# Second cross-attention: value matmuls of even and odd key tiles in two column halves of TensorE, four in a row

**Trace summary.** The page is one execution under the profiler, slowest core; times in us unless marked ns, Lnnn a source line. Parts: engine busy times, 40 slices in busy tenths (PEclk is TensorE's granted clock), DMA queues, the critical chain, the costliest instruction groups (busy, mean ns, idle before and its releaser), DMA issues.

```text
span 2121.8 us, 20784 instructions
## 1 busy us (share of the span) xinstructions
PE 1837.0 (87%) x6864; PEld 890.2 (42%) x6864; DVE 1215.1 (57%) x2599; ACT 889.2 (42%) x1719; POOL 409.3 (19%) x298
## 2 busy tenths in 40 slices
PE   7999989985666766678899868999989999979997
PEld 3466644431333333334444333333333333345885
DVE  1377746686788788885653734544542444333555
ACT  0177720115777677773111232444412444414552
POOL 1000020015676677652100100000000000003000
PEclk9999999996999899999999988999999999989999
DMA  7133210005544354431200111112100111310001
GB/s 283 30 76 76 61 80 0 0 28 130 96 101 104 80 100 104 100 85 30 110 0 1 64 30 31 34 45 73 38 19 1 45 45 34 131 40 1 1 1 40
DMA packets 209337, 124.48 MB, mean 59 GB/s; under 512 B 192848, under 2 KB 192976, under 8 KB 206416
## 3 DMA queue, kind: packets, MB, share of 16 engines
q1 hardware_dynamic: 208944, 118.97, 22.0%
q10 hardware_dynamic: 288, 4.19, 0.6%
HBM read 43.43 MB, written 2.10 MB: 21 GB/s over the span
## 4 chain that ended last, share of the span: by engine, by line
PE 64%; DVE 15%; issue 6%; POOL 5%; DMA 4%; ACT 4%; SPq 2%; POOLq 0%; DVEq 0%; ACTq 0%
PE psum L509 33%; PE psum L791 11%; PE psum L783 5%; PE psum L566 4%; POOL qa_rt L1622 3%; PE psum L765 3%; DMA qa_words<-qa_r 2%; ACT qa_r L1396 2%; PE psum L546 2%; DVE qa_mx L1057 2%; PE psum L555 2%; PE psum L618 1%; PE psum L665 1%; DVE x_tok L919 1%; DVE qa_mx L1051 1%
## 5 line engine op out<-in xcount | busy, mean ns | idle before, releaser
L1396 ACT ACTIVATE qa_r<-psum,qa_nb,qa_sq 128x1024 uint8<-128x1024 f32 (+1 forms) x299 | 320.3, 1076 | 128.1 <-DVE qa_nb L1064 127.6
L1206 DVE TENSOR_REDUCE ca_mx<-psum 128x1 f32<-128x512 f32 x256 | 173.1, 689 | 202.3 <-PE psum L765 202.3
L618 PE MATMUL psum<-qa_ka,qa_qa 96*128 96x512 bf16 x512 | 167.8, 417 | 133.3 <-ACT qa_r L1396 115.3
L1622 POOL CAST qa_rt<-qa_words 128x2048 bf16<-128x2048 uint8 x128 | 242.1, 1891 | 146.8 <-DMA qa_words<-qa_r 119.0
L791 PE MATMUL psum<-ca_e,ca_v 128*64 128x512 f32 x512 | 261.6, 613 | 0.0
L1532 ACT ACTIVATE ca_e<-psum 128x512 f32<-128x512 f32 x256 | 149.4, 597 | 231.9 <-PE psum L783 230.4
L1051 DVE TENSOR_REDUCE qa_mx<-psum 128x1 f32<-128x1024 f32 x128 | 156.1, 1220 | 16.5 <-PE psum L618 16.3
L1658 POOL TENSOR_TENSOR me_wgl<-me_wg,me_wgh 128x2048 fp32r<-128x2048 f32 x2 | 9.0, 4506 | 716.2 <-ACT me_wgh L1554 716.2
L655 PE MATMUL psum<-qa_rt,qa_v 128*32 128x256 bf16 x1024 | 144.6, 289 | 0.0
L783 PE MATMUL psum<-ca_qs,ca_ks 99*128 99x512 f32 x256 | 124.4, 487 | 2.3 <-ACT ca_e L1532 1.6
L618 PEld LDWEIGHTS psum<-qa_ka,qa_qa 96*128 96x128 bf16 x512 | 31.9, 100 | 223.6 <-ACT qa_r L1396 168.4
(11 more groups left out here) (242 smaller groups left out, 3052.7 us busy)
## 6 DMA issues: line engine op xcount, KB each, us to landing
ca_ks<-ca_kp SPq DMA_DIRECT2D x96, 128.0 KB, 2.3
ca_qs<-ca_qp SPq DMA_DIRECT2D x96, 64.0 KB, 2.0
sa_qs<-sa_high SPq DMA_DIRECT2D x32, 128.0 KB, 2.3
sa_ks<-sa_high SPq DMA_DIRECT2D x32, 128.0 KB, 2.3
qa_ctx<-in_ctx SPq DMA_DIRECT2D x1, 4096.0 KB, 13.8
ca_ctx<-in_ctx SPq DMA_DIRECT2D x2, 2048.0 KB, 10.4
me_w<-in_me_w SPq DMA_DIRECT2D x2, 2048.0 KB, 8.9
x_feat<-in_x_feat SPq DMA_DIRECT2D x2, 1024.0 KB, 7.9
```

The source lines that it names most:

```text
L618: return mm(bank(b), qa_qa[0:3 * HD, h % 2, t, :], qa_ka[0:3 * HD, h % 2, k * 4:k * 4 + 4, :].rearrange("p a b -> p (a b)"), start=True, s ...
L1206: v.tensor_reduce(ca_mx[:, i // 2, i % 2:i % 2 + 1], bank(n % 2), AX_X, ALU.max).then_inc(ca_max, 1)
L1396: return s.activation(qa_r[:, n % 3, key:key + keys], scores, ACT.Exp, bias=qa_nb[:, h % 2, t:t + 1], scale=qa_sq[:, t, h:h + 1], accum_ou ...
L1622: g.tensor_copy(qa_rt[:, p % 3, :, n % 2 * P:(n % 2 + 1) * P].rearrange("p (b j) q -> p b j q", j=2), qa_words[:, n % 3, :, :].bitcast(U8) ...
```

**Starting point.**

- median of 3 runs: 2128.28 us (2122.81 to 2129.34)
- the profiled execution: its time, its span: 2123.75 us, 2121.8 us
- busy TensorE, VectorE, ScalarE, GpSimd: 87%, 57%, 42%, 19% of the span
- mean granted TensorE clock: 0.954 of full speed
- chain of work that ended last, share of the span: TensorE 64%, VectorE 15%, issue 6%, DMA 4%, ScalarE 4%
- from 1352 to 1415 us: TensorE, VectorE, ScalarE busy: 63.0, 31.7, 27.0 us of 63

**Computes.**

```python
def _L1_xattn_ref(hidden_states, memory_tokens, memory_mask, norm_w, wq, wk, wv, wo, wg):
    ...
    x = rmsnorm(hidden_states, norm_w)
    q = (x @ wq.T).reshape(B, L, NH, HD)
    k = (memory_tokens @ wk.T).reshape(B, M, NH, HD)
    v = (memory_tokens @ wv.T).reshape(B, M, NH, HD)
    attn = jnp.einsum('blhd,bmhd->bhlm', q, k) * scale
    attn = jnp.where(memory_mask[:, None, None, :], attn, -jnp.inf)
    attn = jax.nn.softmax(attn, axis=-1)
    attn = jnp.nan_to_num(attn, nan=0.0)
    out = jnp.einsum('bhlm,bmhd->blhd', attn, v).reshape(B, L, C)
    out = out @ wo.T
    gate = jax.nn.sigmoid(x @ wg.T)
    return gate * out
```

**Change tried.** The values of a unit are issued as two blocks of four matmuls, the second block in the unit that follows. Even key tiles write PSUM partitions 0 to 63 and odd ones 64 to 127 of the same bank. Each half keeps its own partial sum; ScalarE copies four pieces instead of two, and `ca_group` adds the halves. Eight buffers for the exponentials instead of four, and the two more tiles for the odd half, take their room from `ca_kp` and `ca_qp`, which have one buffer instead of two. The projections stand at other steps, and so does the division. The loads for the last sublayer wait for the last values.

```diff
-        ca_kp = at("ca_kp", WB + 16, [P, 2, 2, CTX], F32R)
-        ca_qp = at("ca_qp", WB + 32, [P, 2, 2, SEQ], F32R)
+        ca_kp = at("ca_kp", WB + 16, [P, 2, CTX], F32R)
+        ca_qp = at("ca_qp", WB + 32, [P, 2, SEQ], F32R)
-        ca_e = at("ca_e", R + 32, [P, 4, 512])
+        ca_e_lo = at("ca_e_lo", R + 32, [P, 4, 512])
+        ca_e_hi = at("ca_e_hi", WB + 24, [P, 4, 512])
+        ca_os_odd = at("ca_os_odd", WB + 36, [P, 512])
+        ca_zs_odd = at("ca_zs_odd", WB + 38, [P, 512])
-        CA_PROJ = {(0, 2): 0, (0, 6): 1, (1, 2): 2}
+        CA_PROJ = {(0, 6): 0, (1, 1): 1, (1, 4): 2}
+        def ca_e(n):
+            return (ca_e_lo if n % 8 < 4 else ca_e_hi)[:, n % 4, :]
...
+            sp.wait_ge(ca_pv, CE * UNITS)
             load(me_wd[:, :, :], "me_wd", me_load)
...
-            def ca_values(u, k):
-                n, h = u * CE + k, u % HEADS
-                if k == 0 and u >= 2:
-                    pe.wait_ge(ca_oz, 2 * (u - 1))
-                pe.wait_ge(ca_exp, n + 1)
-                mm(bank(4 + u % 2)[0:2 * HD, :], ca_v[:, k, h // 2, h % 2 * HD:h % 2 * HD + 2 * HD],
-                   ca_e[:, n % 4, :], start=(k == 0), stop=(k == KB - 1)).then_inc(ca_pv, 1)
+            def ca_values(u, half):
+                h = u % HEADS
+                if half == 0 and u >= 2:
+                    pe.wait_ge(ca_oz, 4 * (u - 1))
+                for k in range(half * 4, half * 4 + 4):
+                    n, rows = u * CE + k, slice(k % 2 * 2 * HD, (k % 2 + 1) * 2 * HD)
+                    pe.wait_ge(ca_exp, n + 1)
+                    mm(bank(4 + u % 2)[rows, :], ca_v[:, k, h // 2, h % 2 * HD:h % 2 * HD + 2 * HD],
+                       ca_e(n), start=(k < 2), stop=(k >= KB - 2)).then_inc(ca_pv, 1)
...
-                    for i in range(CE + 2):
-                        if i < CE:
-                            ca_scores_t(u, i)
-                            if u + 2 < UNITS:
-                                ca_scores(u + 2, i)
-                            if (h % 4, i) in CA_PROJ and u // 4 + 1 < UNITS // 4:
-                                ca_project(3 * (u // 4 + 1) + CA_PROJ[h % 4, i])
-                        if i >= 2:
-                            ca_values(u, i - 2)
+                    for i in range(CE):
+                        ca_scores_t(u, i)
+                        if u + 2 < UNITS:
+                            ca_scores(u + 2, i)
+                        if (h % 4, i) in CA_PROJ and u // 4 + 1 < UNITS // 4:
+                            ca_project(3 * (u // 4 + 1) + CA_PROJ[h % 4, i])
+                        if i == 1 and h > 0:
+                            ca_values(u - 1, 1)
                         if i == 3 and u + 1 < UNITS:
                             ca_turn_m(u + 1)
+                        if i == 5:
+                            ca_values(u, 0)
+                ca_values(u, 1)
...
             def ca_group(g, piece):
-                dve.wait_ge(ca_oz, 8 * (g + 1))
+                dve.wait_ge(ca_oz, 16 * (g + 1))
...
-                step(v.tensor_scalar(ca_rz[:, 0:P], ca_zs[:, o], 1.0e-30, None, ALU.max))
+                v.tensor_tensor(ca_rz[:, 2 * P:3 * P], ca_os[:, o], ca_os_odd[:, o], ALU.add)
+                step(v.scalar_tensor_tensor(ca_rz[:, 0:P], ca_zs[:, o], 1.0e-30, ca_zs_odd[:, o], ALU.max, ALU.add))
                 step(v.reciprocal(ca_rz[:, P:2 * P], ca_rz[:, 0:P]))
-                v.tensor_tensor(ca_of[:, g % FT, o], ca_os[:, o], ca_rz[:, P:2 * P], ALU.mult).then_inc(ca_grp, 1)
+                v.tensor_tensor(ca_of[:, g % FT, o], ca_rz[:, 2 * P:3 * P], ca_rz[:, P:2 * P], ALU.mult
+                                ).then_inc(ca_grp, 1)
...
-                        if h % 4 == 0 and h > 0 and i % 2 == 1:
-                            ca_group(u // 4 - 1, i // 2)
+                        if h % 4 == 1 and h > 1 and i < 4:
+                            ca_group(u // 4 - 1, i)
...
             def ca_split_high(j):
-                if g >= 2 and part == 0:
+                if g >= 1 and part == 0:
                     for q in ca_stack:
-                        act.wait_ge(q, 96 * (g - 1))
+                        act.wait_ge(q, 96 * g)
...
-            def ca_out(u):
+            def ca_out(u, odd):
...
-                s.copy(ca_os[r, :], o[a:a + HD, :]).then_inc(ca_oz, 1)
-                s.copy(ca_zs[r, :], o[HD - a:2 * HD - a, :]).then_inc(ca_oz, 1)
+                even = odd * 2 * HD
+                s.copy((ca_os, ca_os_odd)[odd][r, :], o[even + a:even + a + HD, :]).then_inc(ca_oz, 1)
+                s.copy((ca_zs, ca_zs_odd)[odd][r, :], o[even + HD - a:even + 2 * HD - a, :]).then_inc(ca_oz, 1)
...
-                        if n >= 4:
-                            act.wait_ge(ca_pv, n - 3)
+                        if n >= 8:
+                            act.wait_ge(ca_pv, n - 7)
...
-                        if k == 1 and h > 0:
-                            ca_out(u - 1)
+                        if k in (4, 6) and h > 0:
+                            ca_out(u - 1, k // 6)
...
-                        if k == 4 and u + 1 < UNITS:
+                        if k == 3 and u + 1 < UNITS:
                             copy_mrow(u + 1)
```

More of the change, by code:

```diff
@@ L478, in _ @@
                     o = slice(i * HD, (i + 1) * HD)
-                    sp.dma_start(ca_ks[o, j, :].bitcast(F32), ca_kp[r, g % 2, kpart, :].bitcast(F32)).then_inc(ca_stack[j], 16)
-                    sp.dma_start(ca_qs[o, j, :].bitcast(F32), ca_qp[r, g % 2, qpart, :].bitcast(F32)).then_inc(ca_stack[j], 16)
+                    sp.dma_start(ca_ks[o, j, :].bitcast(F32), ca_kp[r, kpart, :].bitcast(F32)).then_inc(ca_stack[j], 16)
+                    sp.dma_start(ca_qs[o, j, :].bitcast(F32), ca_qp[r, qpart, :].bitcast(F32)).then_inc(ca_stack[j], 16)
             for q in ca_stack:
@@ L1226, in ca_split_low @@
                     o = slice(part * 512, (part + 1) * 512)
-                    v.tensor_tensor(ca_kp[:, g % 2, 1, o], bank(7), ca_kp[:, g % 2, 0, o].bitcast(F32), ALU.subtract
+                    v.tensor_tensor(ca_kp[:, 1, o], bank(7), ca_kp[:, 0, o].bitcast(F32), ALU.subtract
                                     ).then_inc(ca_low, 1)
                 else:
-                    v.scalar_tensor_tensor(ca_qp[:, g % 2, 1, :], bank(7), SCALE, ca_qp[:, g % 2, 0, :].bitcast(F32),
+                    v.scalar_tensor_tensor(ca_qp[:, 1, :], bank(7), SCALE, ca_qp[:, 0, :].bitcast(F32),
                                            ALU.mult, ALU.subtract).then_inc(ca_low, 1)
@@ L1489, in ca_split_high @@
                 act.wait_ge(ca_proj, j + 1)
-                if g >= 2 and part == 0:
+                if g >= 1 and part == 0:
                     for q in ca_stack:
-                        act.wait_ge(q, 96 * (g - 1))
+                        act.wait_ge(q, 96 * g)
                 if part < 2:
-                    s.copy(ca_kp[:, g % 2, 0, part * 512:(part + 1) * 512], bank(7)).then_inc(ca_high, 1)
+                    s.copy(ca_kp[:, 0, part * 512:(part + 1) * 512], bank(7)).then_inc(ca_high, 1)
                 else:
-                    s.mul(ca_qp[:, g % 2, 0, :], bank(7), SCALE).then_inc(ca_high, 1)
+                    s.mul(ca_qp[:, 0, :], bank(7), SCALE).then_inc(ca_high, 1)
             def copy_mrow(u):
@@ L1507, in ca_out @@
                     act.wait_ge(ca_grp, u)
-                o = bank(4 + u % 2)
-                a = h % 2 * HD
-                s.copy(ca_os[r, :], o[a:a + HD, :]).then_inc(ca_oz, 1)
-                s.copy(ca_zs[r, :], o[HD - a:2 * HD - a, :]).then_inc(ca_oz, 1)
+                o, a = bank(4 + u % 2), h % 2 * HD
+                even = odd * 2 * HD
+                s.copy((ca_os, ca_os_odd)[odd][r, :], o[even + a:even + a + HD, :]).then_inc(ca_oz, 1)
+                s.copy((ca_zs, ca_zs_odd)[odd][r, :], o[even + HD - a:even + 2 * HD - a, :]).then_inc(ca_oz, 1)
             for j in range(3):
@@ L1529, in _ @@
                         act.wait_ge(ca_st, n + 1)
-                        if n >= 4:
-                            act.wait_ge(ca_pv, n - 3)
-                        s.activation(ca_e[:, n % 4, :], bank(2 + n % 2), ACT.Exp).then_inc(ca_exp, 1)
-                        if k == 1 and h > 0:
-                            ca_out(u - 1)
+                        if n >= 8:
+                            act.wait_ge(ca_pv, n - 7)
+                        s.activation(ca_e(n), bank(2 + n % 2), ACT.Exp).then_inc(ca_exp, 1)
+                        if k in (4, 6) and h > 0:
+                            ca_out(u - 1, k // 6)
                         if (h % 4, k) in CA_PROJ and u // 4 + 1 < UNITS // 4:
                             ca_split_high(3 * (u // 4 + 1) + CA_PROJ[h % 4, k])
-                        if k == 4 and u + 1 < UNITS:
+                        if k == 3 and u + 1 < UNITS:
                             copy_mrow(u + 1)
-                ca_out(u)
+                for odd in range(2):
+                    ca_out(u, odd)
             act_std(act, 5)
```

**Estimate beforehand.** TensorE was taken as the bound in the second cross-attention. Values -87 us, late stacking DMAs +21, batch ends +5, maxima and longer group work +5 gave -56 us net: 2072 us, range 2042 to 2116.

**After the run.** The edit saved 2.3% of the run time.

| | before | after |
|---|---|---|
| median | 2126.14 us (4 runs) | 2077.14 us (4 runs, 2074.2 to 2080.2) |
| ratio, 95% interval | | 0.9768 [0.9747, 0.9788] |
| the profiled execution's span | 2121.8 us | 2072.5 us |
| busy TensorE, VectorE, ScalarE | 87%, 57%, 42% | 84%, 59%, 45% |
| TensorE busy, idle, of the span | 1837.0, 284.8 us | 1730.8, 341.7 us |

The account below looks back on a forecast made before the run.

Parts of the forecast that it names:

- the forecast saving of the values: Second cross-attention: a head's value matmuls go from 7.7 to 5.0 us, saving 2.7 us, over 32 heads 87 us.
- The two passes of one matmul share a half, so they can't overlap: Value matmuls: four take 5 slots of 0.43 us, up to 2.7 us if weight loads delay the partner; 2.5 us taken.
- The stacking DMAs come 3 us late in each of seven groups, 21 us: After a group's last projection, moved to step 4: 7 us of path against some 4 us of TensorE work left.
- ScalarE's two more copies a unit, counted only at the batch ends: Two more copies were counted only at each batch's end, with four more additions, within 5 us in all.
- Batch ends, 5 us in all: Each batch's end gets two more copies and four more additions, costing 5 us in all.
- VectorE's maxima and the longer division, 5 us: Faster TensorE steps meet VectorE's 0.69 us maximum, so scores wait; some 5 us for those and the longer group work.
- If the halves did not overlap, 2142 us: Strongest opposite case: a block takes 3.6 us, 17 us saved in all against 31 us given back, about 2142 us.
- the forecast's 31 us: Total given back over the kernel: 21 us late stacking, 5 us batch ends, 5 us maxima and longer group work.

**Why the prediction was right, and which of its steps were wrong.**

The forecast was 2072 us in a range of 2042 to 2116, and 2077.14 us was measured. The direction and the main cause were right: value matmuls of neighbouring key tiles that write different column halves stream at the same time. With the same blocks of four but one column half per block, a block took 3.58 us instead of 1.87 and the kernel 2164.17 us. The overlap is thus worth 87 us, and without it the change would have been a loss of 36 us against the kernel before. The Trainium skill, in "TensorE: Matmul & The Clock Gate" under "Measured speedup vs the span model", has 2.38 times for three column tiles of 32. The trace here agrees in kind, with 3.58 / 1.87 = 1.9 times for two halves.

That the forecast saving of the values was 87 us too is chance: it was meant against the kernel before, where the blocks saved 127. That the total came within 5 us is luck as well, since misses of opposite sign met:

- **"The two passes of one matmul share a half, so they can't overlap", five slots, 2.5 us a block.** The count of slots failed. A block took 1.87 us, four slots of 0.43 us and 0.14 us: both passes of an even tile's matmul run with a pass of the odd one's. A head's values fell from 7.7 to 3.7 us, not to 5.0; over 32 heads that saves 127 us instead of 87. How TensorE orders the passes to need only four slots, the trace doesn't show.
- **The stacking DMAs come 3 us late in each of seven groups, 21 us.** Right in kind, too small: 32.5 us in seven waits, against 2.0 us before. Six are 3.8 us on average; the seventh is 9.8 us, since the 2 MB context load goes out just before the DMAs it delays. The forecast had 7 us from the end of the projection to the landing and 4 us of TensorE work in that time. In a wait of 3.74 us the work was 4.0 us, but the path took 7.8 us, and 1.3 us of it were not in the forecast: ScalarE copies the values out before it splits the projection, and in five of the seven groups it first sat idle for 3.1 us until VectorE's division, which the change had moved into the same head, was done. With the key DMAs sent as soon as keys are split, the split ahead of the copies and the context load behind the DMAs, the wait was 4.5 us and the kernel 32 us faster. No run took these three edits apart.
- **The granted clock.** The sum had no term for it. TensorE idles in those waits, and the block behind each of them took 3.2 to 3.6 us instead of 1.87, with 0.50 to 0.65 of full speed granted, near the lower level of 1.2 GHz. With matmuls of no use in the wait the block behind it took 1.87 us in five of seven groups, and the median was 9.9 us lower, though one of four runs lay in the range of the change; in three groups a later block ran at the low clock in its place (0.66). These 9.9 us and the 32 us of the item before share the time behind the wait and don't add up.
- **ScalarE's two more copies a unit, counted only at the batch ends.** This step failed: cut to 16 columns, which leaves the rest of the odd half out of the result, they gave 22 us, 0.81 us in a unit read from the trace. ScalarE was busy for only half of the stage (125.6 us of the 250 us from 1285 to 1535 us), but the copies stood between two exponentials where scores waited for a PSUM bank: TensorE's wait for those exponentials was 16.7 us with full copies and 2.3 us with short ones. The Trainium skill, in "TensorEngine Tiling (Array Packing)" under "PSUM Bottleneck", says that the copies out of PSUM may become the bottleneck after TensorE has become four times as fast. These 22 us, at 1.9 times for the values, agree in kind.
- **Batch ends, 5 us in all.** The wait of the output projection for the divisions rose from 7.8 to 10.0 us in each of two places: 15.6 us became 20.1, 4.5 us more, as forecast.
- **VectorE's maxima and the longer division, 5 us.** The direct waits for the maxima (`DVE ca_mx`) are 3.9 us. The division cost more than that, by way of ScalarE: it is what ScalarE's 3.1 us above were spent on.
- **If the halves did not overlap, 2142 us.** The kernel with one half per block took 2164.17 us, 22 us more. The overlap left out, the costs of the rearrangement show alone, and they are larger than the forecast's 31 us, as in the items above.

So of 127 us, 49 arrived. TensorE was busy 106.2 us less than before and idle 56.9 us more. The runs put 32 us to the stacked operands coming late with the clock behind it, and 22 us to the odd copies. No run had both remedies, so that these two add up is not shown. Batch ends take 4.5 us by the trace. If they do add up, some 20 us are left that no run took apart, and the trace names part of them. In the last group ScalarE waits 3.8 us for the division where no projection hides it, and from block to block that unit, from 1771.6 to 1785.1 us, takes 13.5 us instead of 9.96. And at the start of each batch TensorE idles 2.9 us, which the kernel before does not.

**What to carry to other kernels.**

The fp32 matmuls here, with 64 output rows, went nearly twice as fast once neighbours wrote different column halves (1.87 us a block of four instead of 3.58), both passes of them. But look at what a faster TensorE then meets: each engine's work between two of its waits, not its busy share, and the time from the last product of a group to its first use. And look at what stands ahead of that work on its engine: here a copy that waited for a division held up the split that the next operands needed. A wait of TensorE can have two prices, its own length and the time at the lower clock behind it.

**What the runs showed of the hardware that was not expected.**

- Eight passes of four fp32 matmuls (128 x 64 weights, 512 columns) in alternating column halves took 1.87 us, in one half 3.58 us.
- After 3.7 us without work the granted clock was 0.55 over the next 4.8 us and back at 1.00 after it. With 14 matmuls of 0.24 us in such a gap it stayed at 1.00 there, but some 10 us later it was 0.66 over 5.0 us, although TensorE had idled only 1.0 of the 5.0 us before.
- With 98 matmuls more, whose result nobody reads, the median fell by 9.9 us.
- Two copies of 0.58 us a unit on an engine that was busy half the time cost 22 us, through the place in its order where they stood.
